# Half of a routed group's one-hots one batch later on GpSimd, and the normalisation ahead of the routing's steps on VectorE

## What was changed

GpSimd's first four pairs of a group move from ahead of the second copy to behind the root of the same iteration (i = 7, 11), and the last four from there to behind the root of the iteration after (i = 8, 12). The list's matmuls and its move out of PSUM follow one iteration later (i = 9, 13), and the sum of the two lists (`join`) goes from i = 13 to i = 14. On VectorE `normalise` goes ahead of the routing's steps of h = 5; in iterations 6, 10 and 14 `triangle` goes from h = 4 to h = 2 and `sums` from h = 5 to h = 4.

```diff
@@ GpSimd, iteration i @@
+                    if i == 14:
+                        R.join(pool)
                     if i in GROUP_AT:
                         R.below(pool, GROUP_AT[i])
                     if kq:
                         copy_first(i + 2, 0)
-                    if i == 13:
-                        R.join(pool)
...
-                    if i < NB - 1 and i - 1 in GROUP_AT:
-                        g = GROUP_AT[i - 1]
-                        pool.wait_ge(R.split_ok, 2 * g + 2)
-                        for k in range(2 * GROUPS[g][0], 2 * GROUPS[g][0] + 4):
-                            R.hot(pool, k)
                     if kq:
                         copy_first(i + 2, 1)
...
                         R.kept(pool, GROUP_AT[i])
                     if i < NB - 1 and i - 1 in GROUP_AT:
                         g = GROUP_AT[i - 1]
+                        pool.wait_ge(R.split_ok, 2 * g + 2)
+                        for k in range(2 * GROUPS[g][0], 2 * GROUPS[g][0] + 4):
+                            R.hot(pool, k)
+                    if i < NB and i - 2 in GROUP_AT:
+                        g = GROUP_AT[i - 2]
                         for k in range(2 * GROUPS[g][0] + 4, 2 * GROUPS[g][1]):
                             R.hot(pool, k)
@@ TensorE @@
-                        if h == 12 and i < NB and i - 2 in GROUP_AT:
-                            R.enter_group(pe, GROUP_AT[i - 2], ps[0:VT, M1, LS])
+                        if h == 12 and i < NB and i - 3 in GROUP_AT:
+                            R.enter_group(pe, GROUP_AT[i - 3], ps[0:VT, M1, LS])
@@ ScalarE @@
-                        if h == 13 and i < NB and i - 2 in GROUP_AT:
-                            R.listed_out(act, GROUP_AT[i - 2], ps[0:VT, M1, LS])
+                        if h == 13 and i < NB and i - 3 in GROUP_AT:
+                            R.listed_out(act, GROUP_AT[i - 3], ps[0:VT, M1, LS])
@@ VectorE @@
                             maximum(i + 1, h)
+                        if h == 5 and tail:
+                            normalise(i - 1)
                         if i in GROUP_AT:
...
+                            if h == 2:
+                                R.triangle(dve, g)
                             if h == 4:
-                                R.triangle(dve, g)
-                            if h == 5:
                                 R.sums(dve, g)
...
-                        if h == 5 and tail:
-                            normalise(i - 1)
```

## The program it belongs to

```python
x = _layernorm(x + self_attention(x))                 # 4 heads
x = _layernorm(x + cross_attention(x, ctx_1024))      # 16 heads, 361 keys
logits = xt @ Ws + bs
topk_w, topk_idx = jax.lax.top_k(logits, 2)
topk_w = jax.nn.softmax(topk_w, axis=-1)
out = jnp.einsum('ted,te->td', expert_outputs(xt), combine)
x = _layernorm(x + out)
```

## The kernel as it stood

| | |
|---|---|
| time, median of 3 (lowest to highest) | 665.42 us (663.97 to 665.53) |
| span of the profiled execution (its own time is not given apart from the span) | 659.8 us |
| TensorE busy, matmul / weight load | 623.2 us (94%) / 531.4 us |
| VectorE / ScalarE / GpSimd busy | 375.0 / 314.6 / 292.8 us |
| chain that ended last | PE 82%, DVE 7%, POOL 3%, issue 3%, ACT 2% |
| mean granted TensorE clock | 0.978 |
| group 1's first four pairs of one-hots, first start to last end | 319.91 to 327.63 us |
| its last four pairs | 330.47 to 335.77 us |

### Profiler output for the unedited kernel

The page is one execution under the profiler, slowest core; times in us unless marked ns, Lnnn a source line. Parts: engine busy times, 40 slices in busy tenths (PEclk is TensorE's granted clock), DMA queues, the critical chain, the costliest instruction groups (busy, mean ns, idle before and its releaser), DMA issues.

```text
span 659.8 us, 16890 instructions
## 1 busy us (share of the span) xinstructions
PE 623.2 (94%) x5909; PEld 531.4 (81%) x5910; DVE 375.0 (57%) x997; ACT 314.6 (48%) x813; POOL 292.8 (44%) x526
## 2 busy tenths in 40 slices
PE   7999978999999998999899979999999999999994
PEld 6999955677777776777677768899999999999994
DVE  3778786777777876788677857322222222222245
ACT  2455452777777766777667675121121222112124
POOL 4345465333463349444764252424343342425244
PEclk9999995999999999999989999999999999999998
DMA  8332204565666654444343348688676777666543
GB/s 245 109 93 75 64 28 128 161 195 179 203 191 193 191 136 127 111 127 116 104 109 103 91 143 292 227 271 224 203 212 225 234 231 218 211 196 204 180 138 140
DMA packets 73298, 109.37 MB, mean 166 GB/s; under 512 B 9802, under 2 KB 50834, under 8 KB 72466
## 3 DMA queue, kind: packets, MB, share of 16 engines
q1 hardware_dynamic: 67282, 100.40, 48.9%
q0 software_dynamic: 5952, 8.14, 5.5%
HBM read 73.77 MB, written 12.44 MB: 131 GB/s over the span
## 4 chain that ended last, share of the span: by engine, by line
PE 82%; DVE 7%; POOL 3%; issue 3%; ACT 2%; DMA 1%; SPq 0%; POOLq 0%; DVEq 0%; ACTq 0%
PE ps L804 22%; PE ps L853 11%; PE ps L1610 6%; PE ps L1662 6%; PE ps L1684 6%; PE ps L1637 5%; PE ps L1621 5%; PE ps L1542 3%; PE ps L1705 2%; PE ps L1670 2%; PE ps L1550 2%; PE ps L1531 2%; PE ps L1587 1%; POOL r_ln L365 1%; PE ps L784 1%
## 5 line engine op out<-in xcount | busy, mean ns | idle before, releaser
L2167 DVE TENSOR_REDUCE cmx<-ps 100x1 f32<-100x361 f32 x256 | 134.6, 531 | 61.1 <-PE ps L1610 56.7
L804 PE MATMUL ps<-xsT,W 128*128 128x128 f32 x1408 | 164.5, 275 | 0.0
L804 PEld LDWEIGHTS ps<-xsT,W 128*128 128x128 f32 x1408 | 160.6, 192 | 0.3 <-issue 0.2
L1937 ACT ACTIVATE cpr<-ps 128x300 f32<-128x300 f32 x256 | 104.7, 419 | 58.6 <-PE ps L1621 58.0
L1610 PE MATMUL ps<-st 96*100 96x361 bf16 x256 | 85.7, 338 | 4.7 <-DVE cmx L2167 3.4
L1621 PEld LDWEIGHTS ps<-st 120*128 120x128 bf16 x768 | 62.6, 102 | 32.6 <-issue 9.2
L853 PE MATMUL ps<-WD,hT 128*128 x384 | 88.1, 379 | 0.5 <-issue 0.5
L1621 PE MATMUL ps<-st 120*128 120x100 bf16 x768 | 76.6, 208 | 4.3 <-ACT st L1942 2.0
L853 PEld LDWEIGHTS ps<-WD,hT 128*128 128x128 f32 x384 | 70.6, 190 | 8.9 <-issue 0.5
L1008 DVE TENSOR_SCALAR y<-ps,wt 128x256 f32<-128x256 f32 x28 | 13.6, 484 | 106.3 <-PE ps L853 106.3
L719 POOL DMA_INDIRECT accd<-y,si x28 | 44.9, 1605 | 64.6 <-DMA accd<-y,si 54.5
(11 more groups left out here) (270 smaller groups left out, 1033.8 us busy)
## 6 DMA issues: line engine op xcount, KB each, us to landing
W<-in_wgu SPq DMA_DIRECT2D x32, 1408.0 KB, 6.5
st<-parts SPq DMA_DIRECT2D x192, 115.2 KB, 2.5
WD<-in_wd SPq DMA_DIRECT2D x6, 1024.0 KB, 5.5
cx<-in_ctxT SPq DMA_DIRECT2D x16, 361.0 KB, 4.1
x_sb<-in_x SPq DMA_DIRECT2D x8, 200.0 KB
x1d<-x SPq DMA_DIRECT2D x8, 200.0 KB
x1Td<-x1T SPq DMA_DIRECT2D x8, 200.0 KB, 3.5
x1T_sb<-x1Td SPq DMA_DIRECT2D x16, 100.0 KB, 3.7
```

The source lines that it names most:

```text
L804: mm = pe.matmul(out[:, i * P:(i + 1) * P], self.columns(t, k, c), self.xsT[:, t.par, k, :], start=(k == 0), stop=(k == KC - 1))
L1937: act.activation(pr[:, h % (2 * HG), :], ps[:, B_T + h % 2, 0:NCH * L], ACT.Exp).then_inc(exp_ok, 1)
L2167: dve.tensor_reduce(mx[:, half, hh:hh + 1], ps[0:L, B_S + h % 2, 0:CTX], AX_X, ALU.max).then_inc(max_ok, 1)
```

## Measured

New time over old: 0.9882, so faster.

The kernel takes 657.13 us (median of 6; 654.10 to 657.72) against 665.26 us before (663.10 to 666.38): ratio 0.9882, 95% interval 0.9854 to 0.9910. A second comparison gave 654.88 against 662.88 us, ratio 0.9880 (0.9852 to 0.9909).

What follows compares the result with a forecast made beforehand. TensorE was taken to bound the cross-attention (busy 94% of the span) except in iterations that route. Savings of 5.7 + 0.6 = 6.3 us, all on the path, gave 659.2 us, range 657.5 to 662.0.

Steps and rivals of the forecast that it cites:

- 2.3 + 3.4 = 5.7 us: Iterations 7+8 and 11+12: their 2.89 and 3.99 us over plain ones should go, less about 0.6 us each for rank matmuls.
- 6.3 us: Whole saving forecast: 5.7 us from the routing iterations plus 0.6 us from iterations 6 and 10, all on the path.
- the root, late too, holds up the turn of the normed rows: Iteration 11 before the change: besides the split maxima, the late root also delays TensorE's normed rows; no separate size given.
- the second half of the group's one-hots already ran there without a wait: Gap behind the root: that half ended at 335.77 us, TensorE took the next split maxima at 339.37 us without waiting.
- The way to slower: VectorE stretches one-hots behind the root (7.7 for 5.3 us) in four iterations; TensorE waits, loses clock: about 668 us; slower 0.04.
- 0.3 us in iterations 6 and 10 and at nothing in 14: VectorE's order: half of iteration 6's 0.68 us excess saved in each of 6 and 10; none in 14, VectorE lacking a gap.
- The lists' matmuls only moved: Lists' matmuls in the loop: forecast to move only, with no saving counted.

## Review

### Why the prediction was right in its mechanism and too small in its sum

**The main cause: TensorE no longer waits for split maxima that stood behind one-hots in GpSimd's program.** In iterations 7 and 11 of the kernel before, GpSimd made four pairs of one-hots ahead of the split of the maxima that TensorE wants at h = 12; TensorE idled 2.21 us in each. After the change the split is done 1.8 us or more before it is wanted, and the waits are gone. With GpSimd's part of the change alone, VectorE's order as before, the kernel took 655.51 against 661.71 us of the kernel before on the same chip (ratio 0.9907). The stretch between the logits of iterations 7 and 8 fell from 19.60 to 17.24 us and that between 11 and 12 from 20.65 to 17.23 us: 2.36 + 3.42 = 5.8 us, of which 4.4 us is the idle time itself and 1.05 us the lower clock behind one of the waits (20.65 against 19.60 us). I had forecast 2.3 + 3.4 = 5.7 us there, out of 6.3 us. That step held. One reading beside it did not: I had said that the root, late too, holds up the turn of the normed rows. TensorE's row of that turn in iteration 11 of the kernel before shows no wait, and VectorE had the rows ready at 330.97 us; in iteration 7 they were ready 0.15 us ahead. No term of the sum rested on it.

```profile
331.90 0.56 PE L1712 MATMUL ps<-ident,x 100*128 100x100 f32 x2
```

**The work fits in the gap behind the root, but half a group at a time.** I had argued that the second half of the group's one-hots already ran there without a wait. It holds: the pairs moved there end at 332.47 us, the next split at 333.47, and TensorE takes it at 335.23. With all eight pairs of a group behind the first root, none an iteration later, TensorE waited 3.25 and 4.39 us for the second half's maxima, and the kernel took 668.08 us. With the first four pairs behind the split of the maxima but still ahead of the root it waited 3.99 and 4.13 us for the normed rows, and took 668.06 us. So both halves of the new place count: behind the root, and a batch apart.

**The way to slower did not happen.** It was that VectorE stretches the moved one-hots and TensorE waits again. In the kernel before, the first four pairs took 7.7 us for 5.3 us of work. Timelines of GpSimd and VectorE before, iteration 11:

```profile
321.27 1.67 POOL L364 TENSOR_SCALAR r_vt<-r_tiles,r_vb 100x104 f16<-100x104 f16 x1
322.92 1.38 POOL L365 TENSOR_SCALAR r_ln<-r_lanes,r_lane,r_tok 100x128 f16<-100x128 f16 x1
```

```profile
321.16 0.70 DVE L2184 TENSOR_TENSOR parts<-rf,parts 128x361 bf16<-128x361 f32 x2
...
322.22 0.39 DVE L2174 CAST parts<-kf 128x461 bf16<-128x461 f32 x1
...
322.97 0.62 DVE L2179 TENSOR_TENSOR rf<-kf,parts 128x461 f32<-128x461 f32 x1
```

A one-hot of 0.53 us took 1.67 us beside two subtractions with two SBUF inputs each and a conversion to bf16 (0.70 + 0.39 us, about the excess of 1.14), one of 0.79 us took 1.38 us beside another such subtraction (0.62). The Trainium skill (GPSIMD Engine Reference, 1. Specifications) states that GpSimd shares its SBUF interfaces with VectorE and contends with its instructions that have two SBUF inputs or run in a 2-port mode; the two-input rows agree. Behind the root VectorE mostly reduces from PSUM: after the change all sixteen of the first kind lie between 528 and 567 ns, and four pairs take 5.4 us. The stretching has not gone but falls on other work: in iteration 11 after the change a copy of GpSimd ahead of the split takes 1.57 us (0.78 before) and the first step of the root 1.02 us (0.23 before), each beside such a subtraction, and TensorE still waits for neither.

**The step that failed is the sum, "6.3 us", taken from one trace as the whole effect, and the range set on it.** (665.42 less 6.3 is 659.1; I wrote 659.2.) The time fell by 8.1 and 8.0 us in the two comparisons, with an interval of 6.0 to 9.7 us for the first (0.0090 to 0.0146 of 665.26). The range ended 7.9 us below the time before, while the runs of one kernel alone spread over 3 us; it was too narrow on that side.

In the loop the sum was nearly right. From the logits of the first iteration to those of the last the traces save 238.81 - 231.45 = 7.4 us, of which 0.75 us is scatter (iteration 15 took 13.17 us in that one trace, 12.4 us in all others), so 6.6; a second trace of each kernel gives 238.21 - 231.31 = 6.9 us. VectorE's order I had put at 0.3 us in iterations 6 and 10 and at nothing in 14, because VectorE has no idle time there. The order alone saves 0.33 us in 6 and in 10 and 0.09 us in 14, so this term was 0.15 us too small. With GpSimd's part in place it saves 0.33, 0.35 and 0.37 us, but there GpSimd's part had first lengthened TensorE's wait for the normalised rows in 14 from 0.89 to 1.16 us; the order brought it to 0.79.

The term for the two waits, 5.7 us, is right for these traces (5.8 and 5.9 us), but one trace does not give the price of every execution. The clock granted to TensorE behind a wait of 2.2 us fell to 0.50 (1.2 GHz, the lower of its two levels) in one of the two waits of each trace of the kernel before, the second in one, the first in the other; the iteration then lost 1.1 us more (20.75 against 19.60 us). My 5.7 us holds one such fall. In one trace with waits of 2.74 us, the clock fell behind both.

Where the rest of the 8 us comes from stays open: the traces show 0.3 to 0.6 us more than the forecast in the loop, and no gain outside it. The whole spans of the two pairs of traces differ by only 4.8 and 4.7 us, because the time outside the loop came out 2.6 and 2.2 us longer in the traces of the kernel after. Most of that, 2.2 and 1.35 us, lies ahead of the first logits, which the change does not touch; over all eight traces that part varies from 165.9 to 168.8 us. More falls of the clock in the other executions of the kernel before are possible: of 19 timed on one chip, eight with a mean granted clock of 0.980 or more took 659.55 to 660.94 us, ten with 0.978 or less 660.57 to 663.80 us (one with 0.979 took 664.93). Those timed beside the second trace had 0.975 to 0.983, median 0.978, and the traced execution 0.983, so it may have lost less clock than most. No trace shows where the others lost theirs.

**What I had not foreseen: VectorE's order is worth something only together with GpSimd's.** With VectorE's order alone, the one-hots left where they were, the kernel took 662.95 against 661.71 us (ratio 1.0026, interval 0.9996 to 1.0055): no gain. It puts `split` behind the normalisation, the one-hots start later, and the waits for the split maxima grow from 2.2 to 2.74 us: the stretches to the logits of iterations 8 and 12 lose 1.55 and 0.55 us, 1.15 us of the first by a fall of the clock that one trace of the kernel before has there too, while 6 and 10 gain 0.33 each. With the one-hots out of the way the same order saves 1.0 us against the kernel without it, 0.27 us of which only takes back what GpSimd's part adds to the wait in iteration 14.

The lists' matmuls only moved, as said: 0.6 us left the iterations behind 8 and 12 and came back behind 9 and 13 (17.83 to 17.23 us to iteration 9, and 17.90 to 18.52 us to iteration 10 with VectorE's order as before).

### What to carry to other kernels

On an engine that works in program order, look for work that has slack and stands ahead of something that a busy engine wants at a set time; move it behind the last such thing of the iteration, and check that the gap there holds it, in pieces if it does not. Price a wait of TensorE with what its clock does behind it, from more than one execution. Two reorderings of one change can each need the other: try them apart before believing either.

### What the runs showed of the hardware

- TensorE's granted clock fell to 0.50 behind waits of only 2.2 us in an otherwise full loop, in one of two waits in each of two traces; behind 2.74 us in both of one trace. With all eight pairs of one-hots behind the first root, a wait of 3.25 us was followed by 5.75 us at 0.50, and that iteration took 6.0 us more than a plain one (23.22 against 17.22 us), nearly twice the wait. The Trainium skill (TensorE: Matmul & The Clock Gate, What's actually happening) names the two levels, 1.2 and 2.4 GHz; the rows at 0.50 and 1.00 agree.
- GpSimd's elementwise instructions grew 1.7- to 3.2-fold beside VectorE's subtractions of two SBUF tiles (0.79 to 1.38 us; 0.53 to 1.67 us, there beside a conversion too), by about the length of VectorE's instructions (0.59 us beside 0.62, 1.14 us beside 1.09).
